# Joined middle block of a four-stage transformer kernel: order of normalization, gates and weight loads, and three unread products

**Profiler page.** How to read it: one execution, slowest core, us unless ns; L and a number is a source line. 1 busy time by engine, 2 the same in 40 slices (tenths; PEclk the granted TensorE clock), 3 DMA queues, 4 the chain that set the end, 5 groups by cost and what they waited for, 6 DMA issues and landing times.

```text
span 1917.6 us, 33585 instructions
## 1 busy us (share of the span) xinstructions
PE 1778.4 (93%) x14036; PEld 731.8 (38%) x14036; DVE 1112.0 (58%) x1839; ACT 1164.6 (61%) x1354; POOL 85.3 (4%) x98
## 2 busy tenths in 40 slices
PE   1679999999997657899999999999999999999998
PEld 1633333333332536533333333333333333333346
DVE  3063232432224147567777777676767676778887
ACT  1369999999996323555555555555555555555542
POOL 4320000010000130000000000000000000000000
PEclk7889999999998778899999999999999999999999
DMA  7100000000000130000000000000000000000000
GB/s 210 52 17 1 1 1 1 1 12 1 1 1 6 41 73 1 1 1 1 1 1 1 1 1 1 2 1 1 1 1 2 1 1 2 1 1 2 1 1 24
DMA packets 35680, 22.70 MB, mean 12 GB/s; under 512 B 12355, under 2 KB 32334, under 8 KB 35522
## 3 DMA queue, kind: packets, MB, share of 16 engines
q1 hardware_dynamic: 33474, 16.54, 3.4%
q0 software_dynamic: 2048, 3.93, 0.7%
HBM read 13.39 MB, written 7.34 MB: 11 GB/s over the span
## 4 chain that ended last, share of the span: by engine, by line
PE 57%; DVE 1%; issue 0%
PE banks L1992 24%; PE banks L2019 23%; PE banks L2042 2%; PE banks L2034 2%; PE banks L2097 2%; PE banks L2119 1%; PE banks L2074 1%; PE banks L2068 1%; PE banks L2132 1%; DVE x_tokens L1944 0%; PE banks L2081 0%; PE banks L846 0%; PE banks L2109 0%; PE banks L2087 0%; DVE ln_stats L332 0%
## 5 line engine op out<-in xcount | busy, mean ns | idle before, releaser
L1843 ACT ACTIVATE s_a_probs<-banks 128x1024 f32<-128x1024 f32 x512 | 524.3, 1024 | 424.9 <-PE banks L1992 417.6
L1992 PE MATMUL banks<-s_a_q_rows,s_a_k_rows 64*64 64x512 f32 x4096 | 536.3, 594 | 1.8 <-PEq L1459 1.8
L2019 PE MATMUL banks<-s_a_probs,s_a_values 64*64 64x512 f32 x4096 | 532.8, 591 | 0.7 <-DVE s_a_weighted L1903 0.7
L1962 DVE TENSOR_TENSOR s_a_part_sum<-s_a_probs,s_a_part_sum 128x1024 f32<-128x1024 f32 x384 | 452.7, 1220 | 79.6 <-ACT s_a_probs L1843 79.5
L1030 ACT ACTIVATE s_a_probs<-banks 128x1024 f32<-128x1024 f32 x512 | 477.0, 1056 | 20.7 <-PE banks L1231 18.1
L1256 PE MATMUL banks<-s_a_probs,s_a_v_strip 128*32 128x512 f32 x2048 | 272.8, 605 | 0.4 <-ACT s_a_probs L1030 0.2
L2019 PEld LDWEIGHTS banks<-s_a_probs,s_a_values 64*64 64x64 f32 x4096 | 153.6, 133 | 288.5 <-issue 265.3
L1992 PEld LDWEIGHTS banks<-s_a_q_rows,s_a_k_rows 64*64 64x64 f32 x4096 | 150.2, 133 | 260.4 <-issue 247.1
L1231 PE MATMUL banks<-s_a_q_rows,s_a_k_rows 32*128 32x512 f32 x1024 | 179.9, 495 | 2.0 <-DVE s_a_q_rows L1057 1.2
L1907 DVE RECIPROCAL s_a_inverse<-banks 128x512 f32<-128x512 f32 x32 | 107.4, 3357 | 89.1 <-PE banks L2034 89.1
L1231 PEld LDWEIGHTS banks<-s_a_q_rows,s_a_k_rows 32*128 32x128 f32 x1024 | 77.9, 181 | 191.3 <-ACT s_a_probs L1030 127.1
(11 more groups left out here) (320 smaller groups left out, 1362.8 us busy)
## 6 DMA issues: line engine op xcount, KB each, us to landing
t_w_all<-in_L_ffn_w_dram SPq DMA_DIRECT2D x1, 2048.0 KB, 12.0
x_tokens<-in_L_attn_x_dram SPq DMA_DIRECT2D x4, 256.0 KB, 3.7
t_slot_rows_a<-t_token_rows SPq DMA_DIRECT2D x1, 1024.0 KB, 5.9
t_slot_rows_b<-t_token_rows SPq DMA_DIRECT2D x1, 1024.0 KB, 18.6
t_w_all<-in_L_ffn_w_dram SPq DMA_DIRECT2D x2, 512.0 KB, 5.6
s_t_dispatched_rows_a<-t_slot_rows_a SPq DMA_DIRECT2D x4, 256.0 KB, 3.5
t_expert_rows_a<-s_t_expert_rows_a SPq DMA_DIRECT2D x8, 128.0 KB, 1.8
s_t_dispatched_rows_b<-t_slot_rows_b SPq DMA_DIRECT2D x4, 256.0 KB, 4.2
```

Of the source, the lines that this page charges most:

```text
L1843: nc.scalar.activation(probs[:, n % PROBS, :, :], ps[:, bank:bank + 2, :], ACT.Exp, scale=SCALE)\
L1962: nc.vector.tensor_tensor(part_sum[:, j % 2, :, :], probs[:, (it * NT + j) % PROBS, :, :], other, ALU.add)\
L1992: ins = nc.tensor.matmul(ps[half(c), bank, :], k_rows[half(s), par, kt * P + D * c:kt * P + D * (c + 1)], q_rows[half(s), it % 2, :], star ...
L2019: last = nc.tensor.matmul(ps[half(s), ACC + r, :], values[half(r), pair % 2, j, half(s)], probs[half(r), n % PROBS, s, :], start=(j == 0), ...
```

**Old kernel.**

| what | before |
|---|---|
| time, median of 3 | 1925.97 us (1921.46 to 1927.45) |
| time of the profiled execution | 1919.73 us |
| its span | 1917.6 us |
| TensorE busy | 1778.4 us, 93% |
| ScalarE busy | 1164.6 us, 61% |
| VectorE busy | 1112.0 us, 58% |
| GpSimd busy | 85.3 us, 4% |
| mean granted TensorE clock | 0.962 of full speed |

**Task.**

```python
x = x + 0.5 * _L0_ffn_ref(_layernorm(x), ...)    # top-1 of 8 experts, capacity 256
x = x + _L0_attn_ref(_layernorm(x), ...)         # 16 heads of 8
x = x + 0.5 * _L0_ffn_ref(_layernorm(x), ...)    # top-1 again
x = x + 0.5 * _L1_ffn_ref(_layernorm(x), ...)    # top-2 of 8 experts
x = x + _L1_attn_ref(_layernorm(x), ...)         # 16 heads of 64
x = x + 0.5 * _L1_ffn_ref(_layernorm(x), ...)    # top-2 again

def _L1_ffn_ref(x, router_w, w1, w2):
    logits = x_flat @ router_w.T
    probs = jax.nn.softmax(logits, axis=-1)
    weights, indices = jax.lax.top_k(probs, 2)
    hidden = jax.nn.relu(jnp.einsum('nc,ecf->nef', x_flat, w1))
    out_all = jnp.einsum('nef,efc->nec', hidden, w2)
    sel = jnp.take_along_axis(out_all, indices[:, :, None], axis=1)
    return jnp.sum(sel * weights[:, :, None], axis=1)
```

**Patch.**

- A first exponential of one column is run ahead of ScalarE's work in the block.
- On ScalarE the gates of chunk 0 are weighed after step 1, ahead of the rows of chunk 1 (before: after step 3, behind them). Rows and copies of chunks 2 and 3 move to steps 10 to 13, the gates of chunks 2 and 3 to step 14.
- On VectorE chunks 2 and 3 are normalized before the first step (before: at steps 2 and 10), chunk 2 before the shift of chunk 0's logits and chunk 3 between it and the choice. The later shifts and choices move up.
- On TensorE the logits of chunk 1 come at step 0, the transposes of chunks 2 and 3 at steps 4 and 7, the last logits at step 8.
- SyncE starts the loads of layer 5's weights once the last chunk's rows are gathered (before: at the block's start).
- TensorE waits for chunk 0's gathered rows and then makes three products of the identity and the old `xnT` into PSUM bank 4, which nothing reads.

```diff
--- before.py
+++ after.py
@@ -1486,6 +1486,7 @@
             c_up_done, c_hidden_ready, c_down_done, c_added = (sem("c_up_done"), sem("c_hidden_ready"), sem("c_down_done"),
                                                                sem("c_added"))
             bias_added = sem("bias_added")
+            first_exp = psb("first_exp", [P, 1])
 
             def piece_bank(i):
                 return 2 + i % 2
@@ -1505,6 +1506,7 @@
 
             @block.sync
             def _(sp):
+                sp.wait_ge(second.returned[LAST], TPC * 16)
                 load_attention_weights(k, sp)
 
             @block.gpsimd
@@ -1553,6 +1555,8 @@
                         nc.scalar.activation(fourth[:].rearrange("r g e -> r (g e)"), power_banks(), ACT.Square)\
                             .then_inc(power_left, 1)
 
+
+                nc.scalar.activation(first_exp[:], k.ones[:, 0:1], ACT.Exp)
                 rows(0)
                 turn_in(0)
                 for n in range(len(steps)):
@@ -1560,21 +1564,20 @@
                     if n >= HIDDEN:
                         act.wait_ge(c_down_done, n - HIDDEN + 1)
                     nc.scalar.activation(hidden_c[:, n % HIDDEN, :], ps[:, n % 4, :], ACT.Relu).then_inc(c_hidden_ready, 1)
-                    if n == 3:
+                    if n == 1:
+                        top_c.weigh_gates(act, 0)
                         rows(1)
-                        top_c.weigh_gates(act, 0)
                         turn_in(1)
                     if n == 10:
                         top_c.weigh_gates(act, 1)
+                        rows(2)
                     if n == 11:
-                        rows(2)
+                        turn_in(2)
                     if n == 12:
-                        turn_in(2)
+                        rows(3)
+                    if n == 13:
+                        turn_in(3)
                     if n == 14:
-                        rows(3)
-                    if n == 16:
-                        turn_in(3)
-                    if n == 17:
                         top_c.weigh_gates(act, 2)
                     if n == 18:
                         act.wait_ge(k.a1_loaded, 96)
@@ -1621,20 +1624,18 @@
 
                 normalize(0)
                 normalize(1)
+                normalize(2)
                 top_c.shift(dve, 0, PROJ)
+                normalize(3)
                 top_c.choose(dve, 0)
                 for n, (c, e) in enumerate(steps):
-                    if n == 2:
-                        normalize(2)
+                    if n == 3:
+                        top_c.shift(dve, 1, PROJ)
                     if n == 5:
-                        top_c.shift(dve, 1, PROJ)
-                    if n == 6:
                         top_c.choose(dve, 1)
                     if n == 10:
-                        normalize(3)
-                    if n == 14:
                         top_c.shift(dve, 2, PROJ)
-                    if n == 15:
+                    if n == 12:
                         top_c.choose(dve, 2)
                     if n in (18, 22, 27):
                         normalize({18: 4, 22: 5, 27: 6}[n])
@@ -1723,6 +1724,10 @@
                     last.then_inc(piece_done, 1)
 
                 pe.wait_ge(k.t2_loaded, 48)
+                pe.wait_ge(second.returned[0], TPC * 16)
+
+                for _ in range(3):
+                    nc.tensor.matmul(ps[:, 4, :], k.ident[:], k.xnT[:, 0:CH], start=True, stop=True)
                 turn(0)
                 up(0)
                 up(1)
@@ -1738,15 +1743,15 @@
                         up(ups)
                         ups += 1
                     down(n)
-                    if n == 1:
+                    if n == 0:
                         logits(1, 2)
-                    if n == 6:
+                    if n == 4:
                         pe.wait_ge(top_c.logits_read, 2)
                         turn(2)
-                    if n == 12:
+                    if n == 7:
                         pe.wait_ge(c_xT_ready, 3)
                         turn(3)
-                    if n == 13:
+                    if n == 8:
                         logits(2, NCH)
                     if n in (21, 25, 29):
                         m = NCH + (n - 21) // 4
```

**Outcome.** New time over old: 0.9895, so faster.

| what | before | after |
|---|---|---|
| median time | 1924.38 us (4 runs, 1921.46 to 1927.45) | 1904.11 us (4 runs, 1903.53 to 1905.24) |
| ratio, 95% interval | | 0.9895 [0.9877, 0.9913] |
| time of the profiled execution | 1919.73 us | 1905.24 us |
| its span | 1917.6 us | 1903.4 us |
| mean granted TensorE clock | 0.962 | 0.966 |

The kernel became 20.3 us faster. Busy times hardly changed (TensorE 1778.4 to 1780.2 us, VectorE 1112.0 to 1112.5 us): work was moved, not removed.

The account below looks back on a forecast made before the run. In the joined middle block no engine is full; the order of VectorE's and ScalarE's work sets the end. Gains of 2.9 us at the head and 14 us in the steps, 17 cut to 16: 1925.97 - 16 = 1910 us, range 1902 to 1918.

Parts of the forecast that it names:

- idle time at the head takes in the two normalizations: Block head: chunks 2 and 3 normalized in VectorE's idle time; first addition at 710.0 instead of 712.90, 2.9 us gained.
- the steps without normalizations take 33 us: Steps 0 to 17: 47.0 us become 33 us, from 28 us VectorE need, 30 us products and some waiting; 14 us gained.
- the half-level stretch goes with the wait ahead of it: Steps 0 to 17: TensorE's 1.2 GHz stretch after its 3.98 us wait for chunk 3's rows goes, within the 14 us.
- the gathered rows come 1.5 us sooner without the loads beside them: Block head: 1.5 us off the 11.61 us wait for gathered rows, now free of weight loads; a guess.
- the sum of 17 us cut to 16, since some waits come back: Whole block: head and step gains sum to 17 us, taken as 16 because some waits will come back.
- The rival, steps 0 to 17 at the half level throughout, near 1936 us: Steps 0 to 17: TensorE stays at half level, 30 us of products become 60, ending near 1936 us; slower 0.02.

**Why the prediction was right.**

The forecast was 1910 us, range 1902 to 1918, and faster with a chance of 0.93. The kernel took 1904.1 us against 1924.4 (ratio 0.9895, interval 0.9877 to 0.9913): right in direction and range, and 4 us too cautious in the gain, 20.3 us against 16. Part of this is the choice of the one execution that was read, and there the sizes fitted by some luck, as told below.

The main cause of the gain is the new order of work in the joined middle block. With the order alone, without the later loads, the first exponential and the unread products, the kernel took 1907.6 us, 17.0 us below before. Steps 0 to 17, from layer 4's first addition to the first normalization for layer 5, shrank from 46.98 to 34.20 us in that run and to 32.68 us with the whole change. Starting the loads later gave the next part: with only them at the block's head again the kernel took 1907.4 us, about 3 us more than the 1904.1 of the whole change; the intervals overlap, and the traces show the sooner rows.

- **Step: idle time at the head takes in the two normalizations.** Right. VectorE had waited 3.76 us for chunk 0's logits and 6.89 us for its exponentials; with two more normalizations of 5 us ahead of the first addition, that addition still came at 709.38 us instead of 712.90, 3.5 us sooner against 2.9 forecast. From the first update (VectorE adding gathered rows to chunk 0) to the first addition it took 24.71 us instead of 25.87, so the head's order itself gave 1.2 us and the sooner rows the other 2.4. Moving the gates alone does not do this: in the run that only weighed chunk 0's gates and wrote chunk 1's rows sooner, the exponentials came at 702.87 instead of 708.39, but the first addition only 1.75 us sooner, since TensorE's first down product then came last. By the medians that run still gained 9.1 us (1915.5 us), of which its trace accounts for about half. The run with only the other part of the order took 1912.2 us, 11.2 us below the 1923.4 us of before on the same chip; there chunk 1's late rows held the fourth normalization for 2.30 us. So each part of the order pays alone, and together they gave 17.0 us.

- **Step: the steps without normalizations take 33 us.** Right: 32.68 us, with 28 us of VectorE's work, 30 us of products at the full level and 3 us for waits forecast, and 27.12, 29.55 and 3.13 measured. The fit of the products is partly luck: the same steps before hold about 31.3 us of them at the full level (37.67 us busy, less half of the 12.7 us at 0.50), and 29.55 remained because some 2 us now run ahead of the first addition, which the sum did not count. Of the waits, only 2.35 us stood at a choice, the last one; the other 0.79 was for chunk 2's rows.

- **Step: the half-level stretch goes with the wait ahead of it.** Before, TensorE waited 3.98 us for chunk 3's rows and then ran at the half clock. Right, and worth about 6 of the 14.3 us that the steps gained, as much as the waits that are gone (TensorE's idle time in the steps fell from 9.31 to 3.13 us); 2 us more are products that now run ahead of the first addition. The kernel before with four unread products in the wait of 3.98 us, and nothing else changed, took 1916.2 us, 8.4 us less by the medians and 6.3 us by the ratio (interval 3.5 to 9.2); the stretch behind the wait was granted 1.00 instead of 0.50, that is 2.4 GHz instead of 1.2. The size of this step is that of one execution: behind a wait of 3.76 us at the same place, in the run with only the gates and chunk 1's rows sooner, the half level lasted some 3 us instead of 13. By the Trainium skill, TensorE: Matmul & The Clock Gate, section "What's actually happening", the half level is the default and activity releases it, and there are two levels, 1.2 and 2.4 GHz; the granted clock of 0.50 behind the idle time and of 1.00 with the wait filled agrees. The 12 us from 740 on in the kernel before do not, for TensorE was busy throughout and stayed at 0.50, nor do the 4 us from 1836 on in the changed kernel, granted 0.50 with TensorE busy ahead of them and in them.

- **Step: the gathered rows come 1.5 us sooner without the loads beside them.** Called a guess, right in kind and too small: the first update came 2.4 us sooner here. Counted from GpSimd's first gather, it came after 6.4 to 6.6 us in the two traced kernels with late loads and after 8.9 to 9.6 us in the six with early loads. The changed kernel with its loads at the head again is one of these (9.5 us against 6.6); there a gather took 5.1 us to land instead of 2.5.

- **Step: the sum of 17 us cut to 16, since some waits come back.** This step missed. No wait came back: layer 5's first scores came 18.2 us sooner. The remaining 2 us between that and the 20.3 us lie in the executions: the profiled one of before, from which the sum was taken, was 4.65 us quicker than its median, and a sum from one quick execution can understate what the median gains. The opposite sign came from a half-level stretch at 1836 us, late in the changed kernel's profiled execution. Five of the six further traced kernels show such a dip there, and the profiled execution of before does not; if most executions of before have it, that is a part of the 4.65 us. What the slower executions of before spend more was not traced and stays open.

- **The rival, steps 0 to 17 at the half level throughout, near 1936 us**, did not come true: the granted clock was 1.00 in all 32.7 us of them.

- **The three unread products** were said to cost nothing, and cost nothing: they ran from 684.78 to 689.13 us, ahead of TensorE's wait of 2.40 us. They gained nothing that could be told either: without them the kernel took 1906.2 us with runs on both sides of 1904.1. The first exponential moved ScalarE's table load of 1.28 us from 706.83 to 676.69, where the engine was idle. The Trainium skill, ScalarE activation tables: per-element evaluation and per-set limits, section "What a function is on this engine", has 1283 ns for one table load, and the trace agrees. Its own share was not measured, but the products and the first exponential together gave nothing that can be told: with both and the new order, but the loads at the head, the kernel took 1907.4 us, and with the order alone 1907.6.

**What to carry to other kernels.**

Look for work that stands inside a tight loop of two coupled engines although its inputs are ready before the loop: idle time ahead of the loop is free, and 10 us moved there shortened the loop by 14 us in the traced executions, 6 of them by the clock. Count a wait of TensorE twice, once for its length and once for the products that may run at the half clock behind it; filling the wait with unread products is a quick test of how much of a loss is clock. And take the sum's base from several executions, for one profiled execution may be some microseconds off the median in either direction.

**What the runs showed of the hardware that was not expected.**

- The half level does not always follow idle time. In the changed kernel TensorE was busy for all 4 us from 1836 to 1840 and was granted 0.50; the same code in the profiled execution of before was granted 1.00. The ends of products are modelled in a trace, so very short gaps between them may not show.
- How long it lasts varies as much: behind a wait of 3.98 us in the kernel before it lasted from 739 to about 752, with TensorE busy from 740 on; behind one of 3.76 us in the kernel with only chunk 0's gates and chunk 1's rows sooner it ended before 744. Behind a wait of 2.35 us in the changed kernel the clock stayed at 1.00, in the kernel with the order alone a short half-level stretch followed the same wait.
- A full level won by unread products was lost again: products until 689.13, 2.4 us of idle time, and by 692 the clock was granted 0.50 again, until about 701.
- Small gathers beside loads of large tensors took about twice as long to land: medians of 4.6 to 5.1 us in the six kernels with early loads, 2.5 and 2.6 us in the two with late loads.
